# The coefficients of a chunked recurrence one slot sooner, with an unread 512-column matmul in two slots of each chunk

## The edit

The coefficients become two products of 384 columns a chunk: the first is made in slot 2 of the chunk before, into its own bank (psC[0]); the second, for slots 1 and 2 together, in slot 0 into psC[1]. With banks split that way, slot 1 has no product and no wait, and the first product waits only for slot 0's last use. In slots 0 and 2 a matmul of 512 columns (ones by keys) into psG is added, ahead of the slot's other work; nothing reads its output. GpSimd's wait before it overwrites the terms is counted anew.

```diff
-    pieces_before = lambda j, i: 3 * j + i
+    first_made, rest_made = (lambda j: 2 * j + 1), (lambda j: 2 * j + 2)
...
-        return PK[:, j % 2, a:a + 2 * NB * 2 * n], psC[i % 2][:, 0:2 * NB * 2 * n]
+        at = 2 * NB * 2 * (0, 0, 2)[i]
+        return PK[:, j % 2, a:a + 2 * NB * 2 * n], psC[min(i, 1)][:, at:at + 2 * NB * 2 * n]
...
                 if j >= 2:
-                    pool.wait_ge(coef, pieces_before(j - 1, 0))
+                    pool.wait_ge(coef, rest_made(j - 2))
...
-            def coefficients(j, i):
-
-                src, dst = piece(j, i)
+            def coefficients(j, half):
+
                 pe.wait_ge(terms, j + 1)
-                pe.matmul(dst, ones[:, :], src, start=True, stop=True).then_inc(coef, 1)
+                pe.matmul(psC[half][:, 0:3 * P], ones[:, :], PK[:, j % 2, half * 3 * P:(half + 1) * 3 * P],
+                          start=True, stop=True).then_inc(coef, 1)
...
+            def keep_clock():
+
+                take_psG()
+                pe.matmul(psG[:, :], ones[:, :], KQ[:, 0, 0:BW], start=True, stop=True)
+
...
                 if i == 0:
+                    keep_clock()
                     coefficients(j, 1)
                     if j:
                         turn_own(j - 1)
-                if i == 1:
-                    pe.wait_ge(updated, used_before(t))
-                    coefficients(j, 2)
+                if i == 2:
+                    keep_clock()
                 if t in at_slot:
                     make_blocks(at_slot[t])
+                if i == 2 and j + 1 < NCH:
+                    pe.wait_ge(updated, used_before(CH * j + 1))
+                    coefficients(j + 1, 0)
                 if i == 3:
-                    if j + 1 < NCH:
-                        pe.wait_ge(updated, used_before(t))
-                        coefficients(j + 1, 0)
                     prefix(j + 1)
...
-                bank = psC[i % 2]
+                bank = psC[min(i, 1)]
...
-                    dve.wait_ge(coef, pieces_before(j, i) + 1)
+                    dve.wait_ge(coef, rest_made(j) if i else first_made(j))
```

More of the change, by code:

```diff
@@ L851, in _ @@
                 if n:
-                    dve.wait_ge(coef, pieces_before(j, i) + 1)
+                    dve.wait_ge(coef, rest_made(j) if i else first_made(j))
                     dve.wait_ge(u_ready, t + 1)
-                    c = bank[:, 0:64 * 2 * n].rearrange("p (m b k t) -> p m b k t", m=2, k=2, t=n)
+                    flat = piece(j, i)[1]
+                    c = flat.rearrange("p (m b k t) -> p m b k t", m=2, k=2, t=n)
                     link(dve.tensor_tensor(A_.rearrange("p (m b) -> p m b", m=2), c[:, :, :, Q_, 0], u, ALU.mult))
@@ L857, in _ @@
                                              A_.rearrange("p (r s) -> p r s", s=4), ALU.subtract))
-                    d = bank[:, 0:64 * 2 * n].rearrange("p (r s k t) -> p r s k t", s=4, k=2, t=n)
+                    d = flat.rearrange("p (r s k t) -> p r s k t", s=4, k=2, t=n)
                     if n == 1:
@@ L862, in _ @@
                     else:
-                        whole = bank[:, 0:64 * 2 * n].rearrange("p (m b x) -> p m b x", m=2, b=NB)
+                        whole = flat.rearrange("p (m b x) -> p m b x", m=2, b=NB)
                         link(dve.tensor_tensor(whole, whole, u.unsqueeze(3).broadcast_to((P, 2, NB, 2 * n)), ALU.mult))
```

## The computation

```python
def step(carry, inp):
    fH, sH, nS = carry
    k_t, v_t, q_t, af_t, as_t, imp_t, pw_t, nu_t = inp
    pred = (einsum('bq,bqv->bv', q_t, fH) + einsum('bq,bqv->bv', q_t, sH)) * 0.5
    err = sum((v_t - pred) ** 2, axis=-1, keepdims=True)
    sur_e = sigmoid(err / (SURPRISE_TEMP + 1e-06))[:, :, None]
    kv = k_t[:, :, None] * v_t[:, None, :]
    delta_fast = kv - k_t[:, :, None] * einsum('bk,bkv->bv', k_t, fH)[:, None, :]
    fH = af * fH + (1.0 - af) * (sur_e * delta_fast)
    delta_slow = kv - k_t[:, :, None] * einsum('bk,bkv->bv', k_t, sH)[:, None, :]
    sH = a_s * sH + (1.0 - a_s) * upd_slow * (sur_e * delta_slow)
    ...
```

## Baseline

| | |
|---|---|
| time, median of 3 (lowest to highest) | 1315.32 us (1312.19 to 1315.96) |
| profiled execution, its own time | 1313.44 us |
| its span in the profile | 1311.7 us |
| mean granted TensorE clock of the span | 0.853 |
| TensorE matmul busy | 1097.7 us (84%) |
| VectorE busy | 793.1 us (60%) |

### One profiled run, no edit

The page is one execution under the profiler, slowest core; times in us unless marked ns, Lnnn a source line. Parts: engine busy times, 40 slices in busy tenths (PEclk is TensorE's granted clock), DMA queues, the critical chain, the costliest instruction groups (busy, mean ns, idle before and its releaser), DMA issues. The chain is left out here.

```text
span 1311.7 us, 30683 instructions
## 1 busy us (share of the span) xinstructions
PE 1097.7 (84%) x11152; PEld 821.4 (63%) x11152; DVE 793.1 (60%) x1782; ACT 571.8 (44%) x1693; POOL 616.1 (47%) x819
## 2 busy tenths in 40 slices
PE   5993787888885639999999999999727999999993
PEld 3451565666663336666666666666626888888883
DVE  1377565455436567777877778777755444454445
ACT  1441111111100118888888888888721222222222
POOL 2233966656414417777787777777476000000000
PEclk8986575756655859999999999999858999999997
DMA  3000000000002033000000000000630000000001
GB/s 96 0 0 1 1 2 2 3 2 2 2 2 68 1 90 72 23 18 16 24 16 19 21 16 24 16 18 8 65 32 1 1 1 1 0 0 0 1 1 64
DMA packets 58062, 24.04 MB, mean 18 GB/s; under 512 B 39168, under 2 KB 57920, under 8 KB 57984
## 3 DMA queue, kind: packets, MB, share of 16 engines
q1 hardware_dynamic: 57984, 22.96, 7.9%
HBM read 16.66 MB, written 2.10 MB: 14 GB/s over the span
## 5 line engine op out<-in xcount | busy, mean ns | idle before, releaser
L1376 POOL TENSOR_TENSOR E<-E,RI 128x512 f32<-128x512 f32 x256 | 263.6, 1040 | 100.2 <-DVE RI L1441 99.7
L1295 PE MATMUL psU<-AT,Z 128*64 128x256 f32 x1024 | 138.6, 391 | 6.9 <-DVE x L1437 6.2
L1946 DVE TENSOR_TENSOR up_early<-up_early,e 128x512 f32<-128x512 f32 (+1 forms) x68 | 46.7, 687 | 155.6 <-PE e L1860 147.5
L1913 ACT ACTIVATE up_early<-e 128x512 f32<-128x512 f32 (+1 forms) x68 | 40.6, 598 | 214.7 <-PE e L1860 214.7
L1468 POOL MEMSET ln3eps<- 128x1 f32 x1 | 0.1, 98 | 276.8 <-POOLq L1836 276.8
L1306 DVE COPY AT<-psA 128x512 f32<-128x512 f32 x128 | 88.5, 692 | 59.5 <-PE psA L1282 57.2
L1876 PE MATMUL e<-down_parts,HH 128*128 128x256 f32 (+1 forms) x544 | 108.9, 283 | 0.7 <-DVE HL L1925 0.7
L1860 PE MATMUL e<-XTH,UH 128*128 128x512 f32 (+1 forms) x256 | 101.2, 395 | 1.7 <-PEq L1615 1.6
L1860 PE MATMUL e<-XTH,UL 128*128 128x512 f32 (+1 forms) x256 | 100.3, 392 | 0.0
L1860 PE MATMUL e<-XTL,UH 128*128 128x512 f32 (+1 forms) x256 | 99.7, 389 | 0.0
L1282 PEld LDWEIGHTS psA<-ident,E 64*128 64x128 f32 x2048 | 73.5, 138 | 32.9 <-issue 22.7
(11 more groups left out here) (336 smaller groups left out, 3304.1 us busy)
## 6 DMA issues: line engine op xcount, KB each, us to landing
x_tok<-in_x_dram SPq DMA_DIRECT2D x2, 2048.0 KB, 8.4
XX<-x SPq DMA_DIRECT2D x64, 64.0 KB, 2.0
CC<-in_ctx_dram SPq DMA_DIRECT2D x64, 64.0 KB, 2.1
up_late<-in_L_ffn_w_up_dram SPq DMA_DIRECT2D x6, 512.0 KB, 8.4
down<-in_L_ffn_w_down_dram SPq DMA_DIRECT2D x1, 2048.0 KB, 8.9
out_dram<-x SPq DMA_DIRECT2D x4, 512.0 KB, 4.2
up_early<-in_L_ffn_w_up_dram SPq DMA_DIRECT2D x2, 512.0 KB, 10.7
nm_w<-in_L_attn_nm_w_dram SPq DMA_DIRECT2D x2, 128.0 KB, 5.0
```

The costliest lines, as they stand in the source:

```text
L1295: mm = pe.matmul(rows(psU, d)[:, :], Z[:, qa % 2, jb, h * HD:(h + 1) * HD], AT[:, (a + d) % RA, jb, :], start=ha == 0 and jb == 0, stop=ha ...
L1376: pool.tensor_tensor(E[:, k % RE, :, :], E[:, k % RE, :, :], RI[:, k % RE, :].unsqueeze(2).broadcast_to((P, 2, NKEY)), ALU.mult).then_inc( ...
L1913: act.activation(SG[0:rows(c), c % 2, :], bk[2 * (c % 2)][P - rows(c):P, :], ACT.Silu).then_inc(sg_ok, 1)
L1946: dve.tensor_tensor(h, SG[0:rows(c), c % 2, :], bk[2 * (c % 2) + (c < NC)][0:rows(c), :], ALU.mult)\
```

## Expected

The prediction took TensorE to bound the recurrence, busy 228 of 284 us at a mean clock of 0.61. Slots +7 us and clock -33 us gave net -26 us: 1290 us, between 1263 and 1328 us.

## Timing with the edit

About level: a run takes 0.46% less time than it did.

| | before | after |
|---|---|---|
| time, median of 20 runs each | 1318.1 us | 1312.06 us (1306.96 to 1319.31) |
| ratio, with its 95% interval | | 0.9954 (0.9939 to 0.9968) |
| span of the profiled execution | 1311.7 us | 1306.9 us |
| mean granted TensorE clock of the span | 0.853 | 0.896 |

The change makes the kernel 6 us faster, 0.46%.

What follows compares the result with a forecast made beforehand.

Steps and rivals of the forecast that it cites:

- the direction: Whole kernel: faster by over 0.3%, chance 0.70; slower by over 0.3%, chance 0.22.
- The prediction's sum: Recurrence: slots +0.4 us a chunk, +7 us over 16, and the clock -33 us, net -26 us.
- the prediction's own prices: Slots 0 to 3: us per chunk for each added or removed matmul, product and wait, at full and half clock.
- What the move takes away: Slots 1 and 3: a wait and a product less, -1.2 us a chunk; a product before the reads less, -0.6 us.
- What slots 0 and 2 cost: Unread matmul and added columns: slot 0 +1.1 us at full, +2.7 at half clock; slot 2 +0.1 or +1.9 us.
- How far the clock rises: Recurrence: filled gaps raise the share of time at full clock from 22 to about 70%.
- What the clock gives back: Recurrence: 136 us turn to full clock, 109 us of it TensorE, which shrinks by 0.3: -33 us.

## Review

### Why the direction was right and the size was not

The main cause of the measured outcome: the move of the coefficients alone (two products a chunk, one slot sooner, no unread matmul) makes the kernel 20.5 us faster (1295.04 against 1315.57 us, ratio 0.9843), and the two unread 512-column matmuls of each chunk give most of that back (whole change: ratio 0.9954, 6 us). The loss is slot 0's matmul: with slot 2's alone beside the move the ratio is 0.9831, with slot 0's cut to 128 columns 0.9846; with slot 0's alone beside the move it is 1.0007.

A slot is one of a chunk's four steps, counted here from the start of its sigmoid to that of the next and added up over the 16 chunks (15 for slot 3) of one profiled execution. The move took 13.9 us off slots 1 and 13.8 off slots 3 and added 10.2 to slots 0 and 2. The unread matmuls then added 17.6 us to slots 0 and 6.1 to slots 2, and took 14.4 off slots 1 and 3: a loss of 9.3 us.

So the direction was right for another reason than the one forecast. The prediction's sum has 7 us of loss from the slots and 33 us of gain from the clock; measured, the new order of the work gained, and the matmuls cost more than the clock gave back. By the prediction's own prices the move alone would have come to an estimated -27 us, as much as the whole change (a chunk: slot 0 +0.14 us at half clock, slot 2 nothing, slot 1 -1.2, slot 3 -0.6); it did not ask what each part was worth alone.

**What the move takes away: right in sum.** The prediction took 1.2 us a chunk off slot 1 (a wait and a product) and 0.6 us off slot 3 (a product ahead of the reads). With the move alone, slots 1 shrank from 58.6 to 44.7 us over 16 chunks, 0.87 us each. Putting only the first product back into slot 3 lengthened slots 3 from 124.3 to 137.2 us, 0.86 us for each of 15, and the kernel from 1295.04 to 1303.24 us.

**What slots 0 and 2 cost: right in sum, and that by luck.** The prediction put slots 0 at +1.6 and slots 2 at +0.6 us a chunk over the kernel before, for the unread matmuls and the added product columns: 35 us in all over 16 chunks. Measured: +22.0 and +11.9 us, 34 us. At either level slot 0 cost less than forecast (+1.1 us at full, +2.7 at half clock; the latter leaves out the 0.41 us of free time that the former takes off, and is +2.3 with it): where the clock is full a slot 0 takes 2.53 us, no longer than the 2.60 before, and where it is half up to 4.74, 2.1 us more. But the mean clock of slots 0 was only 0.61, and only three of the 16 were at the full level throughout. Slot 2 cost more than forecast: +0.7 us a chunk at a clock of 0.95, where +0.1 was put down for the full level. Where slot 2 also makes blocks, the matmul found no free time there: one such slot took 4.36 us against 3.35 with the move alone, both at a clock of 1.00.

**How far the clock rises: nearly right.** The forecast was about 70% of the recurrence at the full level, from 22%. The granted clock rose from 0.61 to 0.82, which at two levels is 2 x 0.82 - 1 = 64%.

**What the clock gives back: the step that failed.** The prediction let all TensorE time that turns to the full level shrink by 0.3, and put the whole of it, 33 us, on the path. Measured with the move in place, the matmuls took 1.6 us off slots 1 and 12.8 off slots 3: 14.4 us. What failed is where the clock rises: mostly where the time does not follow it.
- Slots 1 and 2 reach 0.97 and 0.95, and do not shorten by it. In one chunk slot 1 took 3.10 us at a clock of 1.00 and 3.10 us at 0.50 with the move alone: TensorE sets the time there, but with narrow block matmuls, whose two groups took 1.68 and 1.10 us at 1.00 and 1.68 and 1.12 us at 0.50. Slot 2, where it makes no blocks, took 2.45 us in one chunk and 2.44 with the move alone: VectorE's 2.2 us set the time.
- Slots 0 stay at 0.61. The full clock that the matmul of 2.06 us brings comes after it, in slots 1 and 2.
- In slots 3 the clock did pay: it went from 0.65 to 0.82, so about a third of 124 us, 42 us, turned to the full level, and the slots became 12.8 us shorter. TensorE was busy for 75% of them, 32 of the 42 us, so the factor there was 0.4, over the 0.3 of the forecast.

The prediction also added the gain of the move in slot 1 and that of the clock. They overlap: on the old order of the work the unread matmuls took 10.4 us off slots 1 (58.6 to 48.2), on the new one 1.6.

With the measured 14 us in place of 33 the prediction's own sum, +7 us for the slots, comes to -7 us; what the clock gave back in slots 0 and 2 is inside their +34. The recurrence of the profiled execution became 8.1 us shorter (283.3 to 275.2) and the median 6.0 us.

The Trainium skill ("TensorE: Matmul & The Clock Gate", "Terms") puts the penalty of a throttled clock at the throttled time x (1 - K/N), a half at the lower level. From the move alone to the whole change the half-clock time falls from 0.66 x 266 = 176 to 0.36 x 276 = 99 us, so by that page the clock would give an estimated 38 us; the traces show 14.4 us on the slots that gained, and the measurement decides.

What stays open: the slot sums come from one execution of each kernel, and there the two matmuls cost 9.3 us. Those two executions took 1308.65 and 1300.17 us, 8.5 us apart, which agrees. The medians of the repeated runs are further apart (1.1% by the two ratios, about 15 us): the profiled execution of the move alone was 5 us above its median, and that of the whole change 3 us below. No trace shows what the recurrence took in the other executions.

### What to carry to other kernels

Work added to hold TensorE's clock up is paid at the clock that it finds, in the slot where it stands, and earns only where TensorE sets the pace afterwards, with matmuls that the clock shortens: cost each slot at half clock, and count the gain only over stretches that end in a wait for TensorE and only on shapes that have been seen to take less at the full level. Try the reordering alone first; when a change has two parts that relieve the same stretch, their gains need not add. TensorE did its work here in program order, so a product that is needed later should stand in a slot where TensorE waits anyway (it cost 2.8 us over 16 chunks in slot 2), not ahead of the reads that end the chunk (12.9 us).

### What the runs showed of the hardware

- One unread 512-column matmul of 32-bit data takes 1.10 us at the full and 2.06 us at the half clock, and with the move one in slot 0 of each chunk went with a clock of 0.98 in slots 1 and 2 (0.69 and 0.82 without it). The Trainium skill ("TensorE: Matmul & The Clock Gate", "What's actually happening") says that "the default state is throttled, and activity releases the throttle"; the traces agree: the granted clock of the recurrence went from 0.67 to 0.82 with both matmuls.
- The higher clock did not last into slot 3. With slot 0's matmul alone the clock was 0.98 in slots 2 but 0.66 in slots 3, as low as with none (0.65): in one chunk TensorE was busy for 1.16 of 2.66 us in slot 2 at a clock of 0.94, and all of slot 3 ran at 0.50. With slot 2's matmul, busy for 1.91 of 2.79 us there, slot 3 of the chunk had 0.80.
- Matmuls of 96 and 8 columns with 32-column weights took the same at either level: 32 records of the one 1.68 us at 0.50 and at 1.00, 64 of the other 1.12 and 1.10 us. Transposes with 32-column weights and 128 columns did shorten, 16 records from 1.09 us at 0.50 to 0.67 at 1.00, and the 384-column product from 1.65 to 0.89 us.
- With the move alone, which has the same number of coefficient columns a chunk, the clock was 0.67 in place of 0.61, with TensorE busy for 20 us less (208 of 266 against 228 of 284 us).
